# Start of a state scan: loads dealt out to other queues, warm-up matmuls taken out, first evictions dealt out in turn

**Profiler page.** One profiled execution on the slowest core, in us unless ns is written; L12 is line 12 of the kernel. 1 busy time (PEld: TensorE's weight loads), 2 busy tenths in 40 slices (PEclk: granted clock), 3 DMA queues, 4 the chain that ended last, 5 costly groups with the idle time before them and its releaser, 6 DMA issues. The chain is left out here.

```text
span 1224.7 us, 22802 instructions
## 1 busy us (share of the span) xinstructions
PE 1038.1 (85%) x8335; PEld 757.8 (62%) x8335; DVE 991.5 (81%) x1981; ACT 721.0 (59%) x1524; POOL 601.5 (49%) x899
## 2 busy tenths in 40 slices
PE   8889997675899999999998798681888888778697
PEld 6555653353899999999998566430333333546555
DVE  5999999656798899889985547679999999567475
ACT  5677664064566666666664253374777777147454
POOL 5500000013888888888873131102899999225261
PEclk6699978788899999999999789795999999879889
DMA  3000000021211211121100010002000000000001
GB/s 75 1 2 1 2 1 1 9 105 48 88 54 75 77 65 66 75 77 65 64 2 1 1 24 2 1 0 66 1 0 1 1 0 1 1 1 3 2 1 31
DMA packets 18767, 33.39 MB, mean 27 GB/s; under 512 B 5200, under 2 KB 13888, under 8 KB 18656
## 3 DMA queue, kind: packets, MB, share of 16 engines
q1 hardware_dynamic: 18144, 31.89, 7.9%
q10 hardware_dynamic: 512, 0.05, 0.0%
HBM read 31.02 MB, written 0.92 MB: 26 GB/s over the span
## 5 line engine op out<-in xcount | busy, mean ns | idle before, releaser
L2265 POOL TENSOR_TENSOR m_h_in<-m_dtu,m_bs 128x448 f32<-128x448 f32 x128 | 144.5, 1148 | 69.8 <-DVE m_dtu L2309 52.8
L783 DVE SCALAR_TENSOR_TENSOR l0r_u<-l0r_u,l0r_a_col 128x1024 f32<-128x1024 f32 x110 | 136.2, 1279 | 4.1 <-ACT l0r_u L690 3.9
L2332 DVE TENSOR_TENSOR_SCAN m_hs<-msp_da,m_h_in 128x448 f32<-128x448 f32 x128 | 136.1, 1079 | 2.5 <-ACT msp_da L2292 1.6
L1164 POOL TENSOR_TENSOR bl_sc<-bl_sc,bl_topall 125x1456 f32<-125x1456 f32 x32 | 105.3, 3291 | 58.3 <-ACT bl_topall L1326 58.3
L690 ACT ACTIVATE l0r_u<-l0r_pu 128x512 f32<-128x512 f32 x218 | 109.4, 637 | 31.2 <-PE l0r_pu L590 31.2
L2228 PE MATMUL msp_py<-m_hc,ident 128*128 128x448 f32 x256 | 118.0, 545 | 0.0
L590 PE MATMUL l0r_pu<-l0r_xs,l0r_eb 32*128 32x256 f32 x896 | 110.3, 474 | 5.8 <-ACT l0r_u L690 3.6
L1401 PE MATMUL bl_pS<-b_qw,bl_xcT 128*125 128x112 f32 x768 | 104.0, 278 | 0.0
L590 PEld LDWEIGHTS l0r_pu<-l0r_xs,l0r_eb 32*128 32x128 f32 x896 | 76.7, 216 | 37.9 <-ACT l0r_u L690 26.9
L2283 ACT ACTIVATE m_bs<-msp_pb 128x448 f32<-128x448 f32 x128 | 69.3, 542 | 44.8 <-PE msp_pb L2212 43.3
L876 POOL MEMSET bq_lT<- 128x256 f32 x1 | 0.3, 313 | 192.8 <-POOLq L508 192.8
(11 more groups left out here) (396 smaller groups left out, 2561.1 us busy)
## 6 DMA issues: line engine op xcount, KB each, us to landing
b_xc<-in_ctx SPq DMA_DIRECT2D x16, 750.0 KB
bl_more<-in_ctx SPq DMA_DIRECT2D x16, 750.0 KB
x_tm<-in_x SPq DMA_DIRECT2D x1, 896.0 KB, 9.6
cw_cT<-in_ctx_headT SPq DMA_DIRECT2D x1, 896.0 KB, 4.4
out_dram<-x_tm SPq DMA_DIRECT2D x4, 224.0 KB, 2.5
l0r_xr<-in_x SPq DMA_DIRECT2D x4, 192.0 KB, 5.1
w_up<-in_L_ffn_w SPq DMA_DIRECT2D x1, 512.0 KB, 4.1
w_down<-in_L_ffn_w SPq DMA_DIRECT2D x1, 512.0 KB, 5.3
```

Of the source, the lines that this page charges most:

```text
L783: ve.scalar_tensor_tensor(state(c, i, r), prev, a_col[:, :], state(c, i, r), ALU.mult, ALU.add).then_inc(s["step"], 1)
L1164: pool.tensor_tensor(sc[0:KP, n % 3, :, :], sc[0:KP, n % 3, :, :], over(topall[0:KP, n % 2, :].unsqueeze(1), [KP, KT + 1, QR]), ALU.subtra ...
L2265: pool.tensor_tensor(h_in[:, n % NU, :], dtu[:, half, cols], bs[:, n % NU, :], ALU.mult).then_inc(s["db"], 1)
L2332: ve.tensor_tensor_scan(hs[:, n % NU, :], da[:, n % 2, 0:CH], h_in[:, n % NU, :], 0.0, ALU.mult, ALU.add).then_inc(s["scan"], 1)
```

**Timings so far.**

| what | us |
|---|---|
| time before, median of 3 (range) | 1225.46 (1223.41 to 1226.4) |
| the profiled execution's own time | 1226.4 |
| its span in the profile | 1224.7 |
| busy PE / DVE / ACT / POOL | 1038.1 / 991.5 / 721.0 / 601.5 |
| last output of the scan stage by VectorE, from the span's start | about 239 |

**Computes.**

```python
def step(h, x_t):
    h = jnp.clip(h * A[None] + x_t[:, :, None] * Bm[None], -10.0, 10.0)
    y = jnp.einsum('bid,id->bi', h, C)
    return (h, y)
...
mu = jnp.mean(x, axis=-1, keepdims=True)
var = jnp.mean((x - mu) ** 2, axis=-1, keepdims=True)
xn = (x - mu) * jax.lax.rsqrt(var + LN_EPS) * ln_w + ln_b
x_proj = jnp.einsum('bld,ed->ble', xn, in_proj_w)
x_ssm, gate = jnp.split(x_proj, 2, axis=-1)
A = -jnp.clip(jnp.exp(A_log), -10.0, -0.01)
out_f = _ssm_scan(x_ssm, A, B_mat, C_mat, reverse=False)
out_b = _ssm_scan(x_ssm, A, B_mat, C_mat, reverse=True)
out = (out_f + out_b) * 0.5 * jax.nn.silu(gate)
return jnp.einsum('bli,di->bld', out, out_proj_w)
```

**Patch.** It does four things, all in the first chunk of the scan stage. The loads move: B, the first x tiles, C and A go from SyncE's queue, and `lnw`, `win` and the rest of x from ScalarE's; the two late loads wait for the first x tiles. The 9 identity matmuls are gone, and the transposes of C and A stand behind the first projection. Chunk 0's 16 copies are dealt out in turn, even ones to ScalarE and odd ones to VectorE (8 each, where it was 10 and 6). ScalarE's statistics and normalisation for the remaining tiles (`root(1)`, `normalise(1)`) move from behind its copies of chunk 0 to the middle of them, and its C and A evictions to behind the first transposed tiles.

```diff
@@ -471,8 +471,7 @@
         half_way = NCH // 2
         WAVES = 4
         FILLS = WAVES * 4
-        OWN = 10
-        IDLE = 6
+        SHARED = FILLS // 2
 
         def scanned(t):
 
@@ -484,9 +483,7 @@
 
         def filling(n):
 
-            if OWN <= n < FILLS:
-                return s["filled_ve"], n - OWN + 1
-            return s["filled"], n + 1 if n < OWN else n + 1 - FILLS + OWN
+            return (s["filled_ve"], n // 2 + 1) if n < FILLS and n % 2 else (s["filled"], n // 2 + 1 if n < FILLS else n - SHARED + 1)
 
         PAIRS = NCH // 2
         REST = slice(1, NCH - 1)
@@ -508,9 +505,11 @@
         with nc.Block() as block:
             @block.sync
             def _(sp):
+                sp.dma_start(bcol[:, :, :], d["L0_attn_B_mat"].rearrange("(h p) s -> p h s", p=P)).then_inc(loads_p, 16)
                 load_x(sp, pair_of_chunks(0), x_first)
-                sp.dma_start(win[:, :], d["L0_attn_in_proj_wT"]).then_inc(loads_w, 16)
-                load_x(sp, REST, x_rest)
+                sp.dma_start(c_gp[:, 0, :], d["L0_attn_C_mat"].rearrange("(g i) s -> g (i s)", i=CPG)).then_inc(loads_x, 16)
+                sp.dma_start(c_gp[:, 1, :], d["L0_attn_A_log"].rearrange("(g i) s -> g (i s)", i=CPG)).then_inc(loads_x, 16)
+                sp.wait_ge(x_first, 16 * TC)
                 sp.dma_start(wout[:, :, :], d["L0_attn_out_proj_wT"].rearrange("(h p) d -> p h d", p=P)).then_inc(loads_late, 16)
                 sp.dma_start(core.x_tm[:, :, :], d["x"].rearrange("b t d -> (b t) d")
                              .rearrange("(n p) d -> p n d", p=T2)).then_inc(loads_late, 16)
@@ -612,16 +611,12 @@
                     last.then_inc(s["y_made"], 1)
 
                 pe.wait_ge(s["built"], 1)
-                for _ in range(IDLE):
-                    pe.matmul(pu[:, 0, 0:P], core.ident[:, :], core.ident[:, :], start=True, stop=True)
+                turn(0)
+                pe.wait_ge(loads_w, 32)
+                project("x", 0)
                 pe.wait_ge(loads_x, 32)
                 for k in range(2):
                     pe.transpose(pu[:, NPU - 1, k * NG:(k + 1) * NG], c_gp[:, k, :], core.ident[0:NG, 0:NG]).then_inc(s["turned"], 1)
-                for _ in range(IDLE // 2):
-                    pe.matmul(pu[:, 0, 0:P], core.ident[:, :], core.ident[:, :], start=True, stop=True)
-                turn(0)
-                pe.wait_ge(loads_w, 32)
-                project("x", 0)
                 pe.wait_ge(s["eb"], 1)
                 pe.wait_ge(s["got"], 2)
                 for c in range(RC):
@@ -642,10 +637,9 @@
 
             @block.scalar
             def _(act):
-                act.dma_start(bcol[:, :, :], d["L0_attn_B_mat"].rearrange("(h p) s -> p h s", p=P)).then_inc(loads_p, 16)
-                act.dma_start(c_gp[:, 0, :], d["L0_attn_C_mat"].rearrange("(g i) s -> g (i s)", i=CPG)).then_inc(loads_x, 16)
-                act.dma_start(c_gp[:, 1, :], d["L0_attn_A_log"].rearrange("(g i) s -> g (i s)", i=CPG)).then_inc(loads_x, 16)
                 act.dma_start(lnw[:, :], d["L0_attn_ln"]).then_inc(loads_w, 16)
+                act.dma_start(win[:, :], d["L0_attn_in_proj_wT"]).then_inc(loads_w, 16)
+                load_x(act, REST, x_rest)
                 load_tables(nc, act, LN_EXP_TABLES)
 
                 def root(k, tiles):
@@ -683,25 +677,25 @@
                         half, j0 = wave(w)
                         for gl in range(4):
                             n = c * FILLS + w * 4 + gl
-                            if OWN <= n < FILLS:
+                            if c == 0 and gl % 2:
                                 continue
+                            if c == 0 and w == WAVES // 2 and gl == 0:
+                                root(1, REST)
+                                normalise(1)
                             act.wait_ge(s["u_made"], n + 1)
                             at = (half * (NG // 2) + gl * 4 + j0) * B
                             act.activation(u[:, c % RC, :, :, at:at + 2 * B].rearrange("p t r x -> p (t r) x"),
                                            pu[:, n % NPU, :].rearrange("p (a x) -> p a x", x=2 * B),
                                            ACT.Copy).then_inc(s["filled"], 1)
 
+                root(0, pair_of_chunks(0))
+                take_turned(0)
                 act.wait_ge(s["turned"], 2)
                 act.activation(cA[:, 0, :], pu[:, NPU - 1, 0:NG], ACT.Copy, scale=0.5).then_inc(s["got"], 1)
                 act.activation(cA[:, 1, :], pu[:, NPU - 1, NG:2 * NG], ACT.Exp).then_inc(s["got"], 1)
-                root(0, pair_of_chunks(0))
-                take_turned(0)
                 keep("x", 0)
                 for c in range(RC):
                     fill(c)
-                    if c == 0:
-                        root(1, REST)
-                        normalise(1)
                     take_turned(c + 1)
                     normalise(c + 2)
                     keep("x", c + 1)
@@ -764,16 +758,16 @@
                 ve.tensor_scalar(cA[:, 1, :], cA[:, 1, :], -0.01, -10.0, ALU.min, ALU.max).then_inc(s["got"], 1)
                 ve.wait_ge(s["got"], 3)
                 ve.tensor_reduce(a_col[:, :], cA[:, 1, :], AX, ALU.min, negate=True).then_inc(s["got"], 1)
-                for n in range(OWN, FILLS):
+                for n in range(1, FILLS, 2):
                     half, j0 = wave(n // 4)
                     ve.wait_ge(s["u_made"], n + 1)
                     at = (half * (NG // 2) + n % 4 * 4 + j0) * B
                     ve.tensor_copy(u[:, 0, :, :, at:at + 2 * B].rearrange("p t r x -> p (t r) x"),
                                    pu[:, n % NPU, :].rearrange("p (a x) -> p a x", x=2 * B)).then_inc(s["filled_ve"], 1)
-                ve.wait_ge(s["filled_ve"], FILLS - OWN)
+                ve.wait_ge(s["filled_ve"], SHARED)
                 ve.wait_ge(s["got"], 4)
                 for c in range(NCH):
-                    ve.wait_ge(s["filled"], c * FILLS + OWN)
+                    ve.wait_ge(s["filled"], (c + 1) * FILLS - SHARED)
                     for i in range(TC):
                         t = c * TC + i
                         for r in range(2):
```

**Effect.** Change in run time: +0.64%.

The changed kernel took 1235.47 us (median of four timed runs, 1233.55 us the fastest of them) against 1225.24 us before. Four of its 23 executions in this comparison, one of those four runs among them, took 1249 to 1253 us and are left out of the ratio, which is 1.0064 with a 95% interval of 1.0042 to 1.0087, some 8 us. In a later comparison it took 1232.14 against 1228.36 us, a ratio of 1.0027 (1.0011 to 1.0044), some 3 us. It is slower both times; how much differs from one comparison to the other.

What follows compares the result with a forecast made beforehand. VectorE's recurrence bounds the later part, TensorE's sequence the first chunks; +2.0 (start of inputs) - 2.4 (copies) + 1.5 (VectorE's statistics) = +1.1 us, carried to the end: 1226.6 us, range 1223.0 to 1231.0.

Steps and rivals of the forecast that it cites:

- the sum: End of chunk 0's inputs: +2.0 - 2.4 + 1.5 = +1.1 us, carried through chunk 3 to the end.
- Earlier loads are worth some tenths: At the kernel's start: the new load order gains some tenths of a us; no figure in the sum.
- The missing identity matmuls: Before chunk 0's inputs: first projection at low clock, 2.07 us and not 1.10; with its transposes +1.2 us.
- C and A behind the projection: Between first projection and the copy releasing chunk 0's inputs: C and A transposes and two evictions add 0.8 us.
- The copies on two engines: Chunk 0's four copy waves: down to 1.8 us each, up to 2.4 us gained; VectorE's statistics give 1.5 back.
- two clock rivals: TensorE's clock: full before chunk 2, time 1221.5 us; or rising a chunk later, some 5 us more; no separate chances.

**Why the prediction was wrong.**

I had forecast 1226.6 us with a range up to 1231.0; the time was 1235.47. That the start of chunk 3's scan hangs on how early TensorE is through with chunk 0's inputs held; the sum missed its largest term.

- **The step that failed: "Earlier loads are worth some tenths".** I read the new order of the queues as a small gain, left it out of the sum, and didn't ask what would fly beside the first x tiles. The four 32 KB loads of those tiles gate the start. Before, one engine issued them first and the four 192 KB loads of the rest of x last, so they needed 2.1 us each. In the change another engine issues the large loads in the same 2 us, and the small ones need 4.1 us; VectorE's first statistics start at 8.14 us instead of 4.23. The new order of the loads is the main cause of the measured loss: with only the loads changed, the kernel before took 1234.62 us, 0.77% more than unchanged (interval 0.55 to 1.00), while of the other parts neither the identity matmuls nor the copies alone made a difference that is shown (the later C and A transposes weren't tried alone). Within it, the rest of x is what delays the tiles: with only the rest of x issued behind them, the statistics started at 4.97 us, and the changed kernel took 1230.28 us against 1232.14 on the same chip, 2.0 us less in the mean (0.5 to 3.6). The 0.77% holds more than the late tiles: in that run the loads of C and A, which also landed late, held back ScalarE's root of the first statistics by a further 1.2 us (10.10 against 8.94 us). With only the loads put back, the changed kernel took 1229.48 us, 0.26% more than the kernel before (0.06 to 0.45); that is less than the 0.64% of the first comparison of the change but about the 0.27% of the second. The Trainium skill says in "DMA: Bandwidth & Descriptors", section "Issuing engines are not separate DMA queues", that DMAs of different engines run on the same 16 DMA engines and interleave. The traces agree, 4.1 against 2.1 us.
- **The missing identity matmuls.** I had charged 1.2 us for the first transposes and projection at half clock. The size was right for the operations (the projection took 2.05 and not 1.10 us) and nearly right for the path: in two profiles that differ in this and in the later copies, and in which `win`, the projection's weights, landed early, the inputs began at 9.37 us with the identity matmuls and at 10.48 without. The profile of the kernel before, where they began at 10.07, had `win` landing 4.8 us after its issue, against 3.1 to 3.3 in three others with the same loads, so it understates this price by 0.7 us. In the time nothing of it can be told: without the matmuls alone it was 1227.67 us, a ratio of 1.0015 whose interval (0.9997 to 1.0033) takes in no difference. The half clock is read from the duration, which is that of the same form at a granted clock of 0.50 (2.07 us); the profile's own row gives 1.00 from 4.5 to 9.3 us, with and without the identity matmuls. That TensorE without work ahead starts at the lower clock agrees with the Trainium skill, "TensorE: Matmul & The Clock Gate", section "What's actually happening", which gives 1.2 GHz as the idle default.
- **C and A behind the projection.** In the changed kernel 0.55 us lay between the end of the projection (13.72 us) and the copy that releases the inputs (14.27 us), against 0.04 before; I had said 0.8.
- **The copies on two engines.** I had reckoned 0.9 us of net gain, from waves of 1.8 us and not 2.4. The waves took 2.06 us. In the changed kernel the time from the first input matmul to the next transposes fell from 10.03 to 9.01 us in one profile and to 9.64 in the other; with the loads put back it was 9.61, with the rest of x behind the tiles 10.66, and with the copies alone changed 12.41 us, 3.06 of them TensorE waiting for VectorE's first copy. So that the first profile has the forecast size is luck. Where VectorE had to finish its statistics of the rest of x first, its first copy came at 14.1 to 14.9 us and the inputs ended 6.7 to 7.6 us behind it, though they had begun at 9.4 to 11.9 us. With the copies alone changed the time was 1227.22 us, no difference shown (0.9989 to 1.0028).
- **The sum.** Chunk 0's inputs ended 3.93 us later and not 1.1. To chunk 3 that was carried nearly whole (4.06 us), as predicted, and this step is the firm one: in all eight profiles (the kernel before, two of the changed one, five versions in between) the scan of chunk 3 began 46.5 to 47.7 us behind the end of chunk 0's inputs. I had carried the shift unchanged to the end of the kernel, and there the profiles don't follow. From chunk 3's scan to the last wait of the stage it took 171.4 us in the kernel before and 172.5 to 177.5 us in the others, the longest with the loads put back. The 7.35 us of lag at the end of the stage hold such a difference: TensorE ran at half clock between about 110 and 117 us where it had been at full clock, one projection took 2.07 us instead of 1.13, and VectorE waited 2.17 us at 156.92 us for the sums. The clock's part is read from the traces and was not isolated by a run. Neither of my two clock rivals came in the changed kernel, full clock before chunk 2 with VectorE's waits ahead of chunks 1 and 3 gone (they were 1.89 and 2.50 us), or full clock a chunk later: the granted clock came to stay at 1.00 at about 54 us before (I had read about 52) and at 59 and 61 us after, later by 5 and 7 us. A later rise did come in four of the five versions in between: the granted clock was 0.53 to 0.66 from 66 to 76 us, where it is 1.00 in the kernel before and in the changed one, and VectorE waited 2.6 to 2.9 us ahead of the next chunk and not 0.3. They include the ones with the loads put back and with the rest of x behind the tiles, so their gain at the start was lost again there.
- **What stays open.** The size of the whole: 0.64% in one comparison, 0.27% in the other, each outside the other's interval. Two profiles of the same changed kernel, with the same first 20 us to 0.1 us, had spans of 1226.1 us at a mean granted clock of 0.917 and 1231.3 us at 0.909. From the end of the scan stage to the end of the span the eight profiles took 980.8 to 986.8 us, a spread as large as the loss, and no run tells why the slow stretches of the clock fall where they do. How the late start becomes time at the end is therefore shown as far as chunk 3 and by the medians, not by the traces in between. Why the delayed rest of x gave 1.9 us and not 3 wasn't tried either; its own later landing (11.35 us) fits, since the end of chunk 0's inputs gained only 2.2 of the 3.2 us.

**What to carry to other kernels.**

Before pricing a reorder of loads, list what is in flight while the gating one is, not only its place in its own queue. Here the bulk loads on another engine's queue were issued 1.4 us earlier, ran beside the urgent ones and made up 3.2 of the 3.9 us by which these landed later. Of the three parts of the change that were tried alone, the loads are the only one that cost time measurably. A copy dealt out to a second engine is only as early as what stands ahead of it there: 3.06 us of waiting here, for statistics that had been harmless before. And a price read against a single profile may hold a coincidence: one load landed 4.8 us after its issue in the profile before and 3.1 to 3.3 us in three others, which made a change of 1.1 us look like 0.4.

**What the runs showed that I had not expected.**

The granted clock of a stretch at the very start can mislead. The changed kernel's row for chunk 0:

```profile
12.00:21.90 9.90, 8.81 (x58) 6.14 (x57) 5.02 (x23) 3.81 (x10) 0.77 (x4) 1.00 0.20 38
```

PEclk stands at 1.00, yet the projection that ran into that stretch (11.67 to 13.72 us) took 2.05 us, the duration that the same form had before at a PEclk of 0.50 (2.07 us) and not the 1.10 us of full clock. At the start of these traces, before the first 0.50 shows, the duration of a known form is the better gauge.

The spread of one kernel was the other surprise: the unchanged kernel ran from 1221.52 to 1231.34 us in 29 runs, as wide as the effect sought. The first three runs (1223.41 to 1226.4) had made it look three times as steady as it is.
